# Two norm blocks with statistics per batch and one product for scores and transpose, and the first combination moved into the block of the second modulation

## The chip, the cores and the metric

The kernel runs on one core of one Trainium2 chip. TensorE is PE in the profile, VectorE is DVE, ScalarE is ACT, GpSimd is POOL, and SyncE is SP, which issues most transfers. Every time is device time in microseconds (us) unless marked ns. The metric is the median time of a run of the whole kernel.

## The reference, cut to what matters

Two transformer layers with adaptive layer norm work on x of 16 batches, 512 rows and 128 columns. Each layer normalises, attends, adds, normalises again, runs a mixture of 8 experts and adds:

```python
mod = (_silu(L0_c) @ L0_wmod).reshape(16, 6, 1, -1)
sa, ca, ga, sb, cb, gb = (mod[:, 0], ..., mod[:, 5])
h = _layernorm(x, axis=-1) * (1 + ca) + sa
x = x + ga * _L0_attn_ref(h, ...)
h = _layernorm(x, axis=-1) * (1 + cb) + sb      # first norm block ("h0")
x = x + gb * _L0_ffn_ref(h, ...)                # combination of two experts' rows per token
mod = (_silu(L1_c) @ L1_wmod).reshape(16, 6, 1, -1)   # second modulation ("m1")
...
h = _layernorm(x, axis=-1) * (1 + cb) + sb      # second norm block ("h1")
x = x + gb * _L1_ffn_ref(h, ...)
```

The expert layers need two things of h: the router's 8 scores of each row, and the rows themselves in memory, since rows are later gathered by token.

## The kernel before, in words

The work is a sequence of blocks, and all engines meet at the end of each. x stays in the on-chip tile `X`, 128 partitions by 64 row groups (4 to a batch) by 128 columns. The order within a block is written out by hand for each engine, with semaphores.

**Norm block** (`hidden_rows`, lines 746 to 876, called once for each layer). First the statistics of all 64 row groups: 64 `bn_stats` (L798), 64 `bn_aggr` (L802) and an addition (L805) on DVE, then one power on POOL over 128x64 (L790), which makes the reciprocal deviations. Only then does a loop over the 16 batches begin, two batches to a turn of the loop, so that buffers alternate. For each batch DVE copies the two columns of the modulation (L816) and writes normalised rows (L819, 4 instructions); PE transposes them (L873); ACT scales and shifts on the way out of PSUM into `hT2` (L844); PE multiplies `hT2` by the gate's 8 columns (L858) and transposes `hT2` back (L865); DVE copies the 32 scores to `SC` (L810), ACT copies the rows to `hn2` (L838), and SP writes them to memory (L778). PE runs one batch behind: transposes of batch b, then scores and transposes back of batch b-1.

**Combination** (lines 1270 to 1325). Each token's two expert rows come back from memory, 256 KB for each of the two in a batch, through a ring of 4 (L1285, issued by SP and by ACT). DVE does all the arithmetic of a batch in a chain: times the first weight (L1311, 4 instructions), plus the second row times the second weight (L1316, 4), times the gate row gb (L1321), plus `X` (L1324). It waits for its own result after each of these.

**Second modulation** (`modulation`, lines 95 to 198, called at L1330 in a block of its own). It loads c and its weights, sets up a 16x2048 table on POOL (L126, L131), applies Silu (L139), multiplies (L179, L180, L183), evicts (L142, L143, L147), clamps two gates in a chain of eight small DVE instructions (L166 to L169, then L173), and spreads one gate over all partitions (L195, L156).

Of the kernel before, what the change touches and what calls it, by code (L numbers as in the profile page):

```python
# [16 lines left out]
P = 128  # L17
B, S, D = 16, 512, 128
NT = S // P
E = 8  # L20
# [36 lines left out]
def adaln_two_layers(nc, I, out):  # L57
    ctx = ExitStack()
    with ctx:
# [35 lines left out]
        def modulation(tag, c_in, w_in, first, gates, gb_rows=None):  # L95
# [12 lines left out]
            with nc.Block() as block:  # L108
                @block.sync
                def _(sp):  # L110
                    sp.dma_start(cT[:, :], c_in).then_inc(s_in, 16)
                    sp.dma_start(wmod[:, :], w_in).then_inc(s_in, 16)
                    if first:
                        for b in range(B):
                            sp.dma_start(X[:, b * NT:(b + 1) * NT, :],
                                         I["x"][b].rearrange("(i p) d -> p i d", p=P)).then_inc(s_rows_x, 16)
                        sp.wait_ge(s_rows_x, 16 * B)

                @block.gpsimd
                def _(pool):  # L120
# [13 lines left out]
                    pool.memset(rstd[:, 0:1], 0.0).then_inc(s_cst, 1)  # L134

                @block.scalar
                def _(act):
                    act.wait_ge(s_in, 16 * 2)
# [7 lines left out]
                    for n in range(4):  # L146
                        act.activation(modT[:, n, :], bank[2][:, 32 * n:32 * n + B], ACT.Copy,  # L147
                                       bias=1.0 if n % 2 == 0 else 0.0).then_inc(s_cp, 1)
                    act.wait_ge(s_bc, 1)
                    act.activation(modT[:, 4, :], bank[5][:, 0:B], ACT.Copy)  # L150

                    for g in range(len(gates)):
                        for q in range(4):
# [3 lines left out]
                                           bank[3 + n % 2], ACT.Copy).then_inc(s_out, 1)  # L157

                @block.vector
                def _(dve):  # L160
                    ch = Chain(dve, s_dve, 8)

# [9 lines left out]
                    if gb_rows is not None:  # L172
                        nc.vector.tensor_copy(gb_rows[:, :], modN[:, GB * D:(GB + 1) * D])  # L173

# [537 lines left out]
        gbB = sb(ctx, "gbB", [P, B, D])  # L712
        identb = sb(ctx, "identb", [P, P], BF16)
# [32 lines left out]
        def hidden_rows(tag, gate_in, rows, SC):  # L746

            s_in, s_st, s_var, s_rstd, s_norm, s_xt, s_h, s_sc, s_bk, s_hn, s_ev = (
                sem(f"{tag}_{n}") for n in ("in", "st", "var", "rstd", "norm", "xt", "h", "sc", "bk", "hn", "ev"))
            s_out = [sem(f"{tag}_out{n}") for n in range(2)]  # L750
            ALL = B * NT
            with ExitStack() as mem:
                gateT = sb(mem, f"gate_{tag}", [P, E])
                bnA = sb(mem, f"bn_{tag}", [P, ALL, 6])
                mvA = sb(mem, f"mv_{tag}", [P, ALL, 2])
                rsA = sb(mem, f"rstd_{tag}", [P, ALL])
# [3 lines left out]
                hn2 = sb(mem, f"hn_{tag}", [P, 2, NT, D])  # L760

                def run(eng, step, tail):

                    for b in range(2):
                        step(eng, b, b, True)
                    with eng.Fori(1, B // 2) as k:
                        for par in range(2):
                            step(eng, 2 * k + par, par, False)
                    tail(eng)

                with nc.Block() as block:
                    @block.sync
                    def _(sp):
                        sp.dma_start(gateT[:, :], gate_in).then_inc(s_in, 16)

                        def step(sp, b, par, first):
                            sp.wait_ge(s_hn, b + 1)
                            sp.dma_start(rows[bass.ds(b * S, S), :].rearrange("(i p) d -> p i d", p=P), hn2[:, par, :, :])\  # L778
# [9 lines left out]
                    def _(pool):  # L788
                        pool.wait_ge(s_var, 1)
                        pool.tensor_tensor(rsA[:, :], mvA[:, :, 1], half[:, 0:1].broadcast_to([P, ALL]), ALU.pow).then_inc(s_rstd, 1)  # L790

                    @block.vector
                    def _(dve):
                        def row(n):
                            return X[:, bass.ds(n, 1), :].rearrange("p o d -> p (o d)")

                        for n in range(ALL):
                            nc.vector.bn_stats(bnA[:, n, :], X[:, n, :])  # L798
                        nc.vector.tensor_copy(mod2[:, 0, :], modT[:, 2:4, 0]).then_inc(s_st, 1)
                        dve.wait_ge(s_st, 1)  # L800
                        for n in range(ALL):
                            nc.vector.bn_aggr(mvA[:, n, :], bnA[:, n, :])  # L802
                        nc.vector.tensor_copy(mod2[:, 0, :], modT[:, 2:4, 0]).then_inc(s_st, 1)
                        dve.wait_ge(s_st, 2)
                        nc.vector.tensor_scalar(mvA[:, :, 1], mvA[:, :, 1], LN_EPS, None, ALU.add).then_inc(s_var, 1)  # L805
                        dve.wait_ge(s_rstd, 1)

                        def scores_out(b, par):
                            dve.wait_ge(s_sc, b + 1)
                            nc.vector.tensor_copy(SC[:, bass.ds(b * NT, NT), :],  # L810
                                                  bank[2 + par][:, 0:NT * E].rearrange("p (i e) -> p i e", i=NT)).then_inc(s_ev, 1)

                        def step(dve, b, par, first):
# [3 lines left out]
                            for i in range(NT):  # L817
                                n = b * NT + i
                                last = nc.vector.tensor_scalar(  # L819
                                    xn2[:, par, i, :], row(n), mvA[:, bass.ds(n, 1), 0], rsA[:, bass.ds(n, 1)],  # L820
                                    ALU.subtract, ALU.mult)
                            last.then_inc(s_norm, 1)
                            if not first:
# [9 lines left out]
                    def _(act):  # L833
                        def natural_out(b, par, first):
# [3 lines left out]
                            act.activation(hn2[:, par, :, :].rearrange("p i d -> p (i d)"), bank[4 + par], ACT.Copy).then_inc(s_hn, 1)  # L838

                        def step(act, b, par, first):  # L840
# [11 lines left out]
                    def _(pe):  # L852
                        def back(b, par, first):
                            pe.wait_ge(s_h, b + 1)
                            if not first:
                                pe.wait_ge(s_ev, b - 1)
                            for i in range(NT):
                                last = nc.tensor.matmul(bank[2 + par][:, i * E:(i + 1) * E], hT2[:, par, i * P:(i + 1) * P],  # L858
                                                        gateT[:, :], start=True, stop=True)
                            last.then_inc(s_sc, 1)  # L860
                            if not first:
                                pe.wait_ge(s_hn, b - 1)
                            for i in range(NT):
                                cols = slice(i * P, (i + 1) * P)
                                last = nc.tensor.transpose(bank[4 + par][:, cols], hT2[:, par, cols], ident[:, :])  # L865
                            last.then_inc(s_bk, 1)

                        def step(pe, b, par, first):
# [9 lines left out]
                        pe.wait_ge(s_in, 16)  # L878
                        run(pe, step, lambda pe: back(B - 1, 1, False))
# [13 lines left out]
        with ExitStack() as mem:  # L893
# [6 lines left out]
            with ExitStack() as route:  # L900
# [31 lines left out]
                OH = 8  # L932
# [338 lines left out]
            with ExitStack() as work:  # L1271
# [3 lines left out]
                s_use, s_add = (sem(f"c0_{n}") for n in ("use", "add"))  # L1275
                s_g = [sem(f"c0_g{n}") for n in range(2 * RING)]
                LINKS = 3
                pairs = ffn0[DUMP:DUMP + 2 * B * S, :].rearrange("(n p) d -> p n d", p=P)

                def load(eng, k):  # L1280

                    def fetch(b, par, first):
                        if not first:
                            eng.wait_ge(s_use, b - RING + 1)
                        eng.dma_start(yg[:, par, k * NT:(k + 1) * NT, :], pairs[:, bass.ds(k * ALL + b * NT, NT), :])\  # L1285
                            .then_inc(s_g[2 * par + k], 16)

                    for par in range(RING):
                        fetch(par, par, True)
                    with eng.Fori(1, B // RING) as q:  # L1290
                        for par in range(RING):
                            fetch(q * RING + par, par, False)

                with nc.Block() as block:
                    @block.sync
                    def _(sp):
                        load(sp, 0)

                    @block.scalar
                    def _(act):  # L1300
                        load(act, 1)

                    @block.vector
                    def _(dve):
                        with dve.Fori(0, B // RING) as q:
                            for par in range(RING):
                                b = q * RING + par
                                ch = Chain(dve, s_add, LINKS, b)
                                dve.wait_ge(s_g[2 * par], 16 * (q + 1))
                                for i in range(NT):  # L1310
                                    last = nc.vector.tensor_scalar(acc[:, par, i, :], yg[:, par, i, :],  # L1311
                                                                   gates[:, 0, bass.ds(b * NT + i, 1)], None, ALU.mult)
                                ch(last)
                                dve.wait_ge(s_g[2 * par + 1], 16 * (q + 1))
                                for i in range(NT):
                                    last = nc.vector.scalar_tensor_tensor(out=acc[:, par, i, :], in0=yg[:, par, NT + i, :],  # L1316
                                                                          scalar=gates[:, 1, bass.ds(b * NT + i, 1)],
# [934 lines left out]
```

## Time and profile before

| what | value |
|---|---|
| three runs | 3632.35, 3629.88 and 3633.06 us, median 3632.35 |
| the profiled execution | 3627.16 us, of which 3625.4 are the span of the trace |
| mean granted clock of PE | 0.914 of full speed |
| busy share of the span | PE 85%, DVE 70%, ACT 55%, POOL 35% |

The span is what the trace covers. In a busy share an engine counts while an instruction of its own runs, so a share says nothing on who waits for whom in one block. The granted clock of PE stands at either 0.50 (1.2 GHz) or 1.00 (2.4 GHz); a value between is a mean over time.

### The profile page before, as it was taken

To read this page: it belongs to the slowest core of one execution; us is meant where nothing else is said; L and a number is where in the kernel's file an instruction comes from. 1 tells how busy PE (TensorE), PEld (TensorE's weight loads), DVE (VectorE), ACT (ScalarE), POOL (GpSimd) and SP (SyncE) were. 2 spreads that over 40 slices of the span, in tenths; PEclk is the share of its full clock that TensorE was granted. 3 is DMA by queue.
4 is the path that set the end of the run, shared out by engine and by line. 5 is a ranking of instruction groups with operands and counts; after the bars stand their busy time and mean duration, and the time that the engine had idled before them with its cause. 6 is when DMAs were issued, how large, how long until landed. Compare 5 with 4: busy or idle time off the path is not lost. (4 is left out here: it accounts for less than half of the span.)

```text
span 3625.4 us, 75145 instructions
## 1 busy us (share of the span) xinstructions
PE 3070.9 (85%) x23455; PEld 2444.0 (67%) x23456; DVE 2546.0 (70%) x7131; ACT 2009.6 (55%) x4933; POOL 1259.1 (35%) x1520
## 2 busy tenths in 40 slices
PE   5999999999999766999933888888888789638998
PEld 3777777777777554899932676676676677537777
DVE  4999999999999749333354787788787777443444
ACT  3777777777777420455512666676676666213443
POOL 0000000000000011677722676676666667115340
PEclk9999999999999857999965999999999999558999
DMA  3110000000000030111130000000000000111111
GB/s 89 31 30 30 30 30 30 30 30 30 30 28 29 25 107 1 41 47 47 46 100 21 2 2 2 2 1 2 2 2 2 2 1 2 38 62 35 39 38 30
DMA packets 97794, 103.49 MB, mean 29 GB/s; under 512 B 22801, under 2 KB 73105, under 8 KB 96929
## 3 DMA queue, kind: packets, MB, share of 16 engines
q1 hardware_dynamic: 76272, 69.89, 6.3%
q0 software_dynamic: 12832, 26.31, 2.6%
q10 hardware_dynamic: 8448, 4.20, 0.4%
q8 instruction: 137, 2.24, 0.3%
q14 instruction: 105, 0.85, 0.1%
HBM read 78.32 MB, written 22.02 MB: 28 GB/s over the span
## 5 line engine op out<-in xcount | busy, mean ns | idle before, releaser
L553 ACT ACTIVATE PN<-duo,nmax 128x512 f32<-128x512 f32 (+3 forms) x1024 | 526.9, 526 | 296.4 <-DVE nmax L437 293.4
L1591 DVE TENSOR_SCALAR PT<-duo 128x384 int32<-128x384 int32 (+1 forms) x768 | 413.5, 592 | 226.1 <-PE duo L1780 219.3
L437 DVE CUSTOM_DVE_ANT_0 duo<-duo,maskW 128x512 f32<-128x512 f32 (+3 forms) x1024 | 474.8, 514 | 20.8 <-PE duo L619 20.6
L1668 ACT ACTIVATE PT<-PT 128x384 f32<-128x384 f32 (+1 forms) x768 | 374.3, 558 | 155.7 <-DVE PT L1591 155.7
L230 POOL TENSOR_TENSOR rstd<-mv,half 128x4 f32<-128x4 f32 x32 | 32.5, 1014 | 1076.2 <-DVE mv L214 1076.1
L618 PE MATMUL duo<-KH,QS 128*128 128x256 f32 (+2 forms) x1024 | 386.0, 388 | 6.6 <-DVE QS L426 3.1
L633 PE MATMUL duo<-ident,PN 128*128 128x128 f32 x2560 | 348.8, 275 | 1.3 <-DVE PT L460 1.3
L633 PEld LDWEIGHTS duo<-ident,PN 128*128 128x128 f32 x2560 | 288.7, 141 | 68.1 <-issue 45.7
L460 DVE COPY PT<-duo 128x512 f32<-128x512 f32 x384 | 261.7, 682 | 79.0 <-PE duo L633 77.9
L619 PE MATMUL duo<-KL,QS 128*128 128x256 f32 (+2 forms) x1024 | 316.1, 325 | 0.0
L1489 POOL TENSOR_TENSOR PT<-PT,Dg 128x256 f32<-128x256 f32 x256 | 197.0, 770 | 321.2 <-ACT PT L1668 318.2
L645 PE MATMUL duo<-PT,V 128*64 128x512 f32 (+3 forms) x2048 | 303.9, 439 | 0.5 <-DVE OT L455 0.5
L1450 POOL TENSOR_TENSOR QS<-QG,hm 128x512 fp32r<-128x512 f32 x256 | 273.5, 1069 | 17.0 <-DVE QG L1523 17.0
L1780 PE MATMUL duo<-QS,KG 128*128 128x256 f32 (+2 forms) x1024 | 247.7, 361 | 16.5 <-POOL QS L1450 13.2
L618 PEld LDWEIGHTS duo<-KH,QS 128*128 128x128 f32 x1024 | 193.4, 189 | 71.1 <-issue 23.9
L645 PEld LDWEIGHTS duo<-PT,V 128*64 128x64 f32 x2048 | 126.8, 136 | 150.3 <-issue 149.0
L1736 PE MATMUL duo<-gp,selg 128*128 128x128 bf16 x1024 | 194.1, 225 | 27.6 <-ACT Dg L1663 20.3
L1751 PE MATMUL duo<-PT,U 128*32 128x128 f32 x2048 | 140.3, 279 | 89.7 <-DVE U L1574 89.7
L619 PEld LDWEIGHTS duo<-KL,QS 128*128 128x128 f32 x1024 | 194.2, 190 | 32.6 <-issue 22.5
L553 ACT ACTIVATION_READ_ACCUMULATOR PN<-duo,nmax 128x1 f32 x1024 | 207.6, 203 | 0.0
L1780 PEld LDWEIGHTS duo<-QS,KG 128*128 128x128 f32 x1024 | 179.8, 200 | 37.9 <-issue 16.7
L1757 PE MATMUL duo<-PT,Vd 128*32 128x128 f32 x3072 | 205.1, 285 | 0.0
(374 smaller groups left out, 7720.0 us busy)
## 6 DMA issues: line engine op xcount, KB each, us to landing
RS<-recd SPq DMA_DIRECT2D x256, 128.0 KB, 2.9
rows<-hn_h SPq DMA_DIRECT2D x32, 256.0 KB, 2.3
W<-in_w SPq DMA_DIRECT2D x3, 1792.0 KB, 12.3
X<-in_x SPq DMA_DIRECT2D x16, 256.0 KB, 5.4
yg<-ffn SPq DMA_DIRECT2D x16, 256.0 KB, 3.7
yg<-ffn ACTq DMA_DIRECT2D x16, 256.0 KB, 4.1
Y<-in_w SPq DMA_DIRECT2D x2, 2048.0 KB, 10.0
out<-X SPq DMA_DIRECT2D x16, 256.0 KB, 2.3
```

The lines of the kernel that those rows point to most:

```text
L437: ins = nc.vector.tensor_tensor_reduce(out=tile, in0=tile, in1=maskW[:, (NT - 1 - i) * P:S], scale=-1.0, scalar=-MASKED, op0=ALU.add, op1= ...
L460: nc.vector.tensor_copy(unit_target(p, u), unit_source(p, u)).then_inc(s_td, 1)
L553: ins = act.activation(PN[:, h % 4, pc:pc + (i + 1) * P], bank[(3 * h + k) % SRING][:, c:c + (i + 1) * P], ACT.Exp, bias=nmax[:, h % 2, i: ...
L618: nc.tensor.matmul(dst, q, KH[:, h, 0:w], start=True, stop=False)
L619: last = nc.tensor.matmul(dst, q, KL[:, h, 0:w], start=False, stop=True)
L633: last = nc.tensor.transpose(unit_bank(p, u)[:, m * P:(m + 1) * P], PN[:, (2 * p + hh) % 4, c:c + P], ident[:, :])
L645: last = nc.tensor.matmul(O[64 * hh:64 * hh + 64, j * P:S], V0[:, j, (2 * p + hh) % H0, :], PT[:, p % 2, hh, c:c + S - j * P], start=(j == ...
L1450: pool.tensor_tensor(QS[:, h % QRING, :], QG[par][:, h // HG1, :].bitcast(F32), hm[:, 0, r:r + 1].broadcast_to([P, S]), ALU.mult).then_inc ...
L1591: nc.vector.tensor_scalar(PT[:, h % PRING, c:c + w].bitcast(I32), bank[(3 * h + k) % SRING][:, m:m + w].bitcast(I32), 0x7FFFFFFF, None, AL ...
L1668: act.activation(pt, pt, ACT.Square, bias=POW_EPS * QUARTER, scale=QUARTER).then_inc(s_p, 1)
L1757: last = nc.tensor.matmul(EARLY[r:r + 32, i * P:(i + 1) * P], Vds[par][:, (n * H1 + h) * VW:(n * H1 + h) * VW + 32], PT[:, h % PRING, c:c ...
L1780: last = nc.tensor.matmul(bank[(3 * h + k) % SRING][:, 2 * P * m:2 * P * m + S - t], KG[par][:, gg, j * P:(j + 1) * P], QS[:, h % QRING, t:S],
```

## The change

In `hidden_rows` the tiles for statistics hold two batches in place of all. DVE computes the sums of batch b+1 before the rows of batch b, and the moments of batch b+1 after them; POOL computes a power of 128x4 for each batch. The identity matrix and the gate's columns stand side by side in `IG` (128x136), so one product of `hT2` with `IG` gives both the rows and the scores; ACT evicts 136 columns for each row group into `hn2`, and DVE copies the scores from there.

The combination becomes four functions that `modulation` calls inside its own block: SP's loads, ACT's multiplication by the first weight, DVE's second product and final addition, and POOL's multiplication by gb. A ring of one-hot tiles in the routing shrinks from 8 to 6, and `gaB` and `gbN` are allocated earlier.

```diff
 def modulation(tag, c_in, w_in, first, gates, gb_rows=None,
+               loads=None, scaled=None, sums=None, gated=None):
   # sync: after the loads of c and of the weights
+        loads(sp)
   # gpsimd: after the 16x2048 table
+        gated(pool)
   # scalar
+        scaled(act, 0, 3)         # ahead of Silu
         ...
+        scaled(act, 3, 10)        # after the evictions into modT (L147)
         ...
+        scaled(act, 10, B)        # after the gate's evictions (L156)
   # vector
+        sums(dve, 0, 4)           # ahead of the chain of eight
         ...
+        sums(dve, 4, B)
 # hidden_rows, vector
-  for n in range(ALL): bn_stats(bnA[:, n, :], X[:, n, :])
-  for n in range(ALL): bn_aggr(mvA[:, n, :], bnA[:, n, :])
...
+  def moments(b, par, first):
+      dve.wait_ge(s_st, b + 1)
+      if not first:
+          dve.wait_ge(s_h, b - 1)
+      tensor_copy(mod2[:, par, :], modT[:, 2:4, bass.ds(b, 1)])
+      for i in range(NT): last = bn_aggr(mv2[:, par, i, :], bn2[:, par, i, :])
+      last.then_inc(s_ag, 1)
+      dve.wait_ge(s_ag, b + 1)
+      tensor_scalar(mv2[:, par, :, 1], mv2[:, par, :, 1], LN_EPS, None, ALU.add).then_inc(s_var, 1)
+  def scores_out(b, par):
+      dve.wait_ge(s_hn, b + 1)
+      tensor_copy(SC[:, bass.ds(b * NT, NT), :], hn2[:, par, :, P:W]).then_inc(s_ev, 1)
+  def step(dve, b, par, first, final):
+      if not final: sums(b + 1, 1 - par)
+      rows_in(b, par, first)        # waits for POOL's power (s_rstd) of batch b
+      if not final: moments(b + 1, 1 - par, first and b == 0)
+      if not first: scores_out(b - 2, par)
 # hidden_rows, tensor: back
-  matmul(bank[2 + par][:, i * E:(i + 1) * E], hT2[:, par, i * P:(i + 1) * P], gateT[:, :])
-  transpose(bank[4 + par][:, cols], hT2[:, par, cols], ident[:, :])
+  matmul(duo[1 + par][:, i // 2, (i % 2) * W:(i % 2 + 1) * W],
+         hT2[:, par, i * P:(i + 1) * P], IG[:, :])
 # combination
+  def loads(sp):
+      for b in range(B):
+          if b >= RING: sp.wait_ge(s_use, b - RING + 1)
+          for k in range(2): sp.dma_start(yg[:, par, k * NT:(k + 1) * NT, :], pairs[...])
+  def scaled(act, lo, hi):
+      for b in range(lo, hi):
+          if b >= RING: act.wait_ge(s_sum, b - RING + 1)
+          for i in range(NT):
+              last = act.activation(acc[:, par, i, :], yg[:, par, i, :], ACT.Copy, scale=gates[...])
+          last.then_inc(s_one, 1)
+  def sums(dve, lo, hi):
+      for b in range(lo, hi):
+          dve.wait_ge(s_one, b + 1)
+          for i in range(NT):
+              last = scalar_tensor_tensor(out=acc[...], in0=yg[...], scalar=gates[...], in1=acc[...])
+          last.then_inc(s_use, 1)
+          if b: residual(b - 1)     # waits s_gb, then X = X + acc of that batch
+      if hi == B: residual(B - 1)
+  def gated(pool):
+      for b in range(B):
+          pool.wait_ge(s_use, b + 1)
+          pool.tensor_tensor(a, a, gbB[:, b:b + 1, :].broadcast_to([P, NT, D]), ALU.mult).then_inc(s_gb, 1)
-  modulation("m1", I["c1"], I["wmod1"], False, [(GA, gaB)], gbN)
+  modulation("m1", I["c1"], I["wmod1"], False, [(GA, gaB)], gbN, loads, scaled, sums, gated)
```

## Rows read from the trace of the kernel before

**Rows 1.** By stretch: us, busy PE, PEld, DVE, ACT, POOL, clock, DMA, GB/s.

```profile
1255.20:1283.10 27.90, 0.00 (x0) 0.00 (x0) 17.15 (x132) 0.00 (x0) 10.52 (x1) 0.50 0.00 1
1283.10:1341.50 58.40, 53.52 (x256) 52.60 (x256) 23.35 (x96) 21.99 (x32) 0.03 (x1) 0.50 0.23 72
...
1854.70:1924.20 69.50, 0.00 (x0) 0.00 (x0) 54.30 (x160) 0.00 (x0) 0.01 (x1) 0.50 0.43 121
1924.20:1942.50 18.30, 11.86 (x45) 9.21 (x45) 2.19 (x9) 4.05 (x12) 3.90 (x4) 0.50 0.08 22
3093.50:3179.80 86.30, 53.53 (x256) 52.60 (x256) 40.49 (x227) 21.99 (x32) 10.53 (x1) 0.50 0.16 49
```

**Rows 2.** Timeline, first norm block before its loop: start, us, instruction, [idle, releaser].

```profile
1272.51 10.52 POOL L790 TENSOR_TENSOR rstd_h<-mv_h,half 128x64 f32<-128x64 f32 x1 [23.26 <-DVE mv_h L805]
```

**Rows 3.** Timeline, one batch of the first norm block's loop, and its last eviction.

```profile
1312.11 1.06 PE L873 MATMUL duo<-ident,xn_h 128*128 128x128 f32 x4
...
1312.96 1.71 PE L858 MATMUL duo<-gate_h,hT_h 128*128 128x8 f32 x8
...
1314.53 1.09 PE L865 MATMUL duo<-ident,hT_h 128*128 128x128 f32 x4
1314.85 0.19 DVE L810 COPY SC<-duo 128x32 f32 x1 [1.41 <-PE duo L858]
1315.00 0.17 DVE L816 COPY mod_h<-modT 128x2 f32 x1
...
1315.41 1.06 PE L873 MATMUL duo<-ident,xn_h 128*128 128x128 f32 x4
...
1337.95 0.60 ACT L838 ACTIVATE hn_h<-duo 128x512 f32<-128x512 f32 x1 [1.77 <-PE duo L865]
```

**Rows 4.** By stretch, in the routing, where L1086 multiplies 128x128 by 128x136.

```profile
1395.00:1400.00 5.00, 4.92 (x21) 4.92 (x22) 5.00 (x24) 0.00 (x0) 0.00 (x0) 0.50 0.01 2
```

**Rows 5.** Timeline, norm of one batch ahead of the first attention.

```profile
59.01 0.87 DVE L208 BATCH_NORM_STATS2 bn<-X 128x6 f32<-128x128 f32 x4 [1.27 <-POOL maskW L519]
...
60.40 0.17 DVE L214 TENSOR_SCALAR mv<-mv 128x4 f32<-128x4 f32 x1
60.65 1.05 POOL L230 TENSOR_TENSOR rstd<-mv,half 128x4 f32<-128x4 f32 x1 [1.68 <-DVE mv L214]
61.74 1.11 DVE L220 TENSOR_SCALAR xn<-X,mv,rstd 128x128 f32<-128x128 f32 x4 [1.17 <-POOL rstd L230]
```

**Rows 6.** Timeline, combination: its first batch and its last instruction.

```profile
1858.35 0.87 DVE L1311 TENSOR_SCALAR acc<-yg,gates 128x128 f32<-128x128 f32 x4 [17.82 <-DMA yg<-ffn]
1859.38 1.14 DVE L1316 SCALAR_TENSOR_TENSOR acc<-yg,gates,acc 128x128 f32<-128x128 f32 x4 [0.16 <-DVE acc L1311]
...
1922.23 0.69 DVE L1324 TENSOR_TENSOR X<-X,acc 128x512 f32 x1
```

**Rows 7.** Timeline, second modulation: Silu and the evictions into `modT`.

```profile
1927.90 0.22 ACT L139 ACTIVATE sT_m<-cT_m 128x16 f32<-128x16 f32 x1 [82.67 <-DMA wmod_m<-in_wmod]
...
1932.96 0.41 ACT L147 ACTIVATE modT<-duo 128x16 f32<-128x16 f32 x4 [0.97 <-PE duo L183]
```

**Rows 8.** Timeline, POOL and DVE together in the routing; a POOL product at 3090.

```profile
1363.60 7.75 POOL L963 TENSOR_TENSOR W1l<-W,W1h 128x3584 fp32r<-128x3584 f32 x1 [19.35 <-ACT W1h L971]
...
1364.07 7.82 DVE L1007 TENSOR_TENSOR rx<-rx,rb 128x512 f32<-128x512 f32 x1 [2.28 <-ACT rx L969]
...
3090.58 1.26 POOL L1472 TENSOR_TENSOR ytmp<-ytmp,gaB 128x512 f32<-128x512 f32 x1 [10.79 <-DVE ytmp L1581]
```

**Rows 9.** Timeline, second attention's start: a DVE copy beside POOL's memsets.

```profile
1943.47 1.22 DVE L210 COPY modb<-modT 128x2 f32<-128x2 f32 x1
...
1944.07 0.60 POOL L1424 MEMSET U<- 128x599 f32 x1
```

**Rows 10.** DMA issues by line of the page: count, KB each, median us to landing.

```profile
rows<-hn_h SPq DMA_DIRECT2D x32, 256.0 KB, 2.3
```

More of the change, by code:

```diff
@@ L92, in adaln_two_layers, with modulation @@
         hT = sb(ctx, "hT", [P, S])
-        def modulation(tag, c_in, w_in, first, gates, gb_rows=None):
+        def modulation(tag, c_in, w_in, first, gates, gb_rows=None, loads=None, scaled=None, sums=None, gated=None):
             s_in, s_silu, s_rows, s_cp, s_cols, s_dve, s_bc, s_out, s_cst, s_chain = (
@@ L117, in _ @@
                         sp.wait_ge(s_rows_x, 16 * B)
+                    if loads is not None:
+                        loads(sp)
                 @block.gpsimd
@@ L161, in _ @@
                     ch = Chain(dve, s_dve, 8)
+                    if sums is not None:
+                        sums(dve, 0, 4)
                     dve.wait_ge(s_cp, 1)
@@ L795, in row, with sums @@
                             return X[:, bass.ds(n, 1), :].rearrange("p o d -> p (o d)")
[L797 to L813, printed above, removed]
+                        def sums(b, par):
+                            for i in range(NT):
+                                last = nc.vector.bn_stats(bn2[:, par, i, :], row(b * NT + i))
+                            last.then_inc(s_st, 1)
+                        def moments(b, par, first):
+                            dve.wait_ge(s_st, b + 1)
                             if not first:
@@ L855, in back, with step @@
                             if not first:
[L856 to L861, printed above, removed]
                                 pe.wait_ge(s_hn, b - 1)
                             for i in range(NT):
-                                cols = slice(i * P, (i + 1) * P)
-                                last = nc.tensor.transpose(bank[4 + par][:, cols], hT2[:, par, cols], ident[:, :])
+                                last = nc.tensor.matmul(duo[1 + par][:, i // 2, (i % 2) * W:(i % 2 + 1) * W],
+                                                        hT2[:, par, i * P:(i + 1) * P], IG[:, :], start=True, stop=True)
                             last.then_inc(s_bk, 1)
-                        def step(pe, b, par, first):
+                        def step(pe, b, par, first, final):
                             pe.wait_ge(s_norm, b + 1)
@@ L1274, in adaln_two_layers @@
                 acc = sb(work, "acc", [P, RING, NT, D])
-                s_use, s_add = (sem(f"c0_{n}") for n in ("use", "add"))
+                s_one, s_use, s_gb, s_sum = (sem(f"c0_{n}") for n in ("one", "use", "gb", "sum"))
                 s_g = [sem(f"c0_g{n}") for n in range(2 * RING)]
-                LINKS = 3
                 pairs = ffn0[DUMP:DUMP + 2 * B * S, :].rearrange("(n p) d -> p n d", p=P)
[L1280 to L1317, printed above, removed]
-                                                                          in1=acc[:, par, i, :], op0=ALU.mult, op1=ALU.add)
-                                last.then_inc(s_use, 1)
-                                dve.wait_ge(s_use, b + 1)
-                                ch(nc.vector.tensor_tensor(acc[:, par, :, :], acc[:, par, :, :],
-                                                           gbB[:, bass.ds(b, 1), :].broadcast_to([P, NT, D]), ALU.mult))
-                                xb = X[:, bass.ds(b * NT, NT), :]
-                                ch(nc.vector.tensor_tensor(xb, xb, acc[:, par, :, :], ALU.add))
-                                ch.end()
```

103 lines of the change are left out of this document (77 added, 26 removed).

## The prediction

> **What bounds the kernel now.** I read the busy time by stretch first, then the timelines of the three stages that the change touches, and then looked elsewhere in the trace for the operations that these stages don't have yet.
>
> The stretches [rows 1] show two norm blocks and the combination with the modulation behind it. The first norm block has a part of 27.9 us in which PE and ACT do nothing and DVE works 17.2 of it: the statistics of all batches. Of the rest, 10.5 are one power on POOL, before which nobody else can go on [rows 2]. Then comes a loop of 58.4 us in which PE is busy 53.5 at the lower clock, 0.50, and DVE only 23.4. The second norm block is the same again, 86.3 us. So each block has a serial front, bound by DVE and POOL, and a loop bound by PE. Its period is read off PE [rows 3]: 0.85 from the transposes to the score products, 1.57 to the transposes back, 0.88 to the next transposes, 3.30 us in all, with no idle time listed at any of the three.
>
> The combination takes 69.5 us, with DVE busy 54.3 and PE, ACT and POOL at nothing [rows 1]. From its first to its last instruction [rows 6] it is 64.6 us, 4.04 to a batch, a chain on DVE alone. The modulation then takes 18.3 us in which DVE works 2.2, so combination and modulation together are 87.8 us.
>
> **The norm blocks, part by part.** The front goes: what stays is one batch's. That one batch is shown [rows 5]: sums from 59.01, addition of epsilon at 60.40, POOL's power of 128x4 from 60.65 for 1.05, rows at 61.74. Lead: 2.73 us in place of 27.9. In it also fall the new copy of the identity into `IG` and the gate's load; if they were late, it would cost about one landing, 2.3 us [rows 10], once in a block.
>
> Then 15 steps. PE's share: the product with 136 columns isn't in this block, but the routing has 128x128 by 128x136 at the same clock: 21 instructions in 5.00 us, 0.238 each, two to a product [rows 4]. Four products are 1.90 us, where scores and transposes back took 2.45 [rows 3]. With 0.87 for the first transposes PE's step would be 2.77 us; at the higher clock less.
>
> DVE's step is now a ring through POOL. From the start of the rows: 1.11 for the rows, and 0.52 for the modulation's copy and the moments, which lie between the sums' end at 59.88 and the addition at 60.40, so the addition starts about 1.6 us in. From the addition to the next rows are 1.34 us in the row (60.40 to 61.74) if nothing else is in between [rows 5]. In between stands DVE's own work: the copy of the scores and the next sums, 0.15 (the pitch from one such copy to the next instruction [rows 3]) and 0.9, so 1.2 with the addition's own issue; it fits beneath POOL, if the copy isn't held. The lower bound is therefore 1.6 + 1.34 = 2.95. The copy can delay POOL by its 0.19, and each second step holds the loop's branch, some 0.3 us that the idle before L816 shows only as part of PE's wait; I take 3.2 as the mean. 15 steps make 48.0.
>
> Tail: from the last rows to the end. 1.25 for rows and wake-up, 0.87 for transposes, the product of batch 14 and that of 15 at 1.90 each, 0.3 until the last result is seen, 0.62 for the eviction (0.60 with 512 columns; now 544), and 2.95 to the end of the stage, as before (1337.95 + 0.60 to 1341.5). Sum 9.8.
>
> One block: 2.73 + 48.0 + 9.8 = 60.5 in place of 86.3, a gain of 25.8; two blocks 51.6. Of it 25 are the front and hardly 1 the cheaper product.
>
> The smaller one-hot ring costs nothing: where PE runs at the lower clock, DVE makes 12 pairs in 5 us and PE takes 10.5 [rows 4], so the lag grows by 1.5, and a ring of 6 holds that. If the low clock lasted through all 128 pairs, the price would be (0.476 - 0.417) x 128 = 7.6 us in either ring.
>
> **The combination, part by part.** DVE loses the first product (0.87) and the gate's product (0.69, the size of L1324); ACT takes the one, below 3.1 even at four times the 0.60 that L838 needs for 512 columns, and POOL the other. POOL's price is shown: a product of 128x512 with a broadcast gate takes 1.26 [rows 8]. DVE keeps 1.14 + 0.69 = 1.83 a batch [rows 6].
>
> If POOL and DVE overlapped freely, the step would be DVE's, 1.95 with two wake-ups. The routing shows that they don't: a DVE product of two on-chip tensors, 128x512, the shape of L1324, took 7.82 us when it was issued 0.5 us into a POOL product of 7.75, and ended when that ended [rows 8]. Both DVE instructions that remain read two on-chip tensors, and so does POOL's. So I add them: 1.14 + 0.69 + 1.26 = 3.09, say 3.1 a batch. The bounds are 1.95 and 3.1 plus wake-ups, 3.4.
>
> Lead: the first rows were there 3.65 us after the block's start (1854.7 to 1858.35) [rows 6], and c with its weights took 3.7 (1924.2 to 1927.9) [rows 7]. SP now issues these ahead of the rows, so first rows land between 3.65 and 7.35; with ACT's product behind them I put DVE's start at 5.5. ACT goes away after three batches for the modulation, 5.5 us from Silu to the last of `modT` [rows 7]; it is back by about 14.5, its next product lies at 15.5, and DVE wants it at 5.5 + 3 x 3.1 = 14.8: a stall of 0.7. DVE's chain of eight is 2.2 [rows 1]. PE's part and the spreading of the gate lie beneath, since ACT is ahead by up to three batches of 3.1 when it leaves again. SP's later loads wait for DVE's use four batches back, 12 us for a landing of about 4, so they're hidden.
>
> Sum: 5.5 + 0.7 + 2.2 + 15 x 3.1 + 3.9 for the last batch (1.14, 0.69, 1.26, 0.69 and a wake-up) + 1.3 for the block's end (1922.92 to 1924.2 before) = 60.1 in place of 87.8, a gain of 27.7.
>
> **The sum.** 51.6 + 27.7 = 79.3. The profiled execution took 3627.2, so it would take 3547.9. The median of the runs shown is 5.2 above that execution; I forecast 3553 for the median.
>
> **Rivals.** *The score copy falls behind POOL.* Before, the copy of the scores came out of PSUM; now it reads and writes on-chip tiles, right where POOL's power begins. A copy of that kind, 128x2, took 1.22 us beside POOL's memsets, against 0.17 alone [rows 9, 3]. If POOL starts first, the copy waits out the power and the sums follow it: 1.30 + 0.15 + 0.9 + 0.2 = 2.55 from the addition to the next rows instead of 1.6, a step of 4.2. In all 30 steps that costs 30 us (3583), in half of them 15 (3568). For it: the copy also waits for ACT's eviction, which by the sums above comes 4.9 us after the rows of its batch, and the copy of that batch is wanted 3.2 + 1.8 = 5.0 after them, a near tie. Against: DVE needed only 0.15 from one small instruction to the next with a wait between [rows 3], and POOL came 0.25 after the addition's start [rows 5]. The Trainium skill's page "SBUF — State Buffer", section "Who interferes with whom", says that a DVE copy in a two-port mode and a GpSimd instruction exclude each other and that the one issued first holds the shared ports to its end. By that rule the tie decides at each step; the trace agrees as far as the 1.22 goes.
>
> *POOL and DVE overlap in the combination after all.* For it: the 7.82 is one row, of a tensor product, not of the four short ones. Then the step is 1.95: 11 steps behind the chain gain 1.15 each and some 2 around it, 15 us more, 3538.
>
> *The rows' transfer becomes the bound, and the kernel is slower.* `hn2` now has rows of 136 columns, so what SP writes is no longer one stretch to a partition. An eviction waits for the landing two batches back, so a step is at least half of landing plus 0.6. Landing is 2.3 now [rows 10]. To lose all 79 us and 7 more, the 30 steps need 2.9 us more each, 6.1, a landing of 11.6. In the loop the DMA engines are busy 0.23 [rows 1]. I give it 3 in 100.
>
> **How the numbers follow.** The measurement can tell 0.2%, 7 us, from no change. The forecast, 3545 to 3563 by its own bounds (steps of 2.95 to 3.4 in the norm blocks, lead and wake-ups in the combination): 52 in 100. The copy behind POOL, in part or in all steps: 24. Overlap in the combination: 15. Slower: 3. No change, by several of these at once: 2. Something else on the faster side: 4. The range 3535 to 3582 takes in the forecast, most of the first rival and most of the second. Faster 0.95, same 0.02, slower 0.03.
>
> **What would show it.** In the norm blocks: rows about 3 us after the stage begins, no long power, a step of 3.2 read from row to row, PE with idle time before its transposes, released by DVE; a copy of scores of over 1 us would be the first rival. In the combination: 3.1 a batch, with DVE's products or residual sums stretched to over 1 us beside POOL's, and the table of the modulation in the same stretch. The forecast fails if a step of either ring is off by half a microsecond: that is 15 us in the norm blocks and 8 in the combination.

## The result and the profile after

The changed kernel takes 3543.74 us, median of four runs (3537.84 to 3548.48); the kernel before took 3631.11 beside it. The ratio is 0.976, 95% interval 0.9743 to 0.9776: faster. The profiled execution took 3537.84, its span 3536.1 (before 3627.16 and 3625.4).

By stretch, the changed kernel; columns as in [rows 1]. The stretches are the first norm block, the combination with the second modulation, the second attention stage and the second norm block:

```profile
1253.90:1307.50 53.60, 28.35 (x192) 24.73 (x192) 42.02 (x240) 22.43 (x32) 16.44 (x18) 0.88 0.27 79
...
1820.60:1876.10 55.50, 12.20 (x45) 9.29 (x45) 42.27 (x89) 23.24 (x76) 29.87 (x19) 0.50 0.58 159
1876.10:3037.00 1160.90, 949.70 (x10304) 776.65 (x10304) 873.25 (x1872) 730.81 (x1425) 759.39 (x930) 0.93 0.01 2
3037.00:3090.50 53.50, 27.67 (x192) 24.06 (x192) 41.64 (x240) 22.43 (x32) 16.43 (x17) 0.90 0.26 79
```

The norm blocks fall from 86.3 to 53.6 and 53.5, the combination with its modulation from 87.8 to 55.5: 97.8 us where the prediction had 79.3. The attention stage between them, in which the change touches nothing, grew by 9.9; the same stretch of the kernel before:

```profile
1942.50:3093.50 1151.00, 950.17 (x10304) 776.34 (x10304) 873.61 (x1872) 731.20 (x1425) 759.08 (x930) 0.94 0.01 2
```

PE, DVE, ACT and POOL are busy there for the same time as before, so the 9.9 us are idle time of all of them. The routing with the first layer's experts took 513.1 (513.2 before), the rest behind the second norm block 445.6 as before, and what lies ahead of the first block 1.3 less. The span is 89.3 shorter. The profiled execution is the fastest of the changed kernel's four, 5.9 below their median.

The timeline of the changed kernel in the first norm block: its start, the rise of the clock, and one step. The lines answer to [rows 2, 3, 5].

```profile
1253.93 0.87 DVE L822 BATCH_NORM_STATS2 bn_h<-X 128x6 f32<-128x128 f32 x4 [8.04 <-PEq L72]
...
1256.62 1.11 DVE L841 TENSOR_SCALAR xn_h<-X,mv_h,rstd_h 128x128 f32<-128x128 f32 x4 [0.36 <-POOL rstd_h L811]
...
1261.50 2.02 PE L895 MATMUL duo<-ig_h,hT_h 128*128 128x136 f32 x8
...
1266.44 0.66 PE L904 MATMUL duo<-ident,xn_h 128*128 128x128 f32 x4 [0.15 <-DVE xn_h L841]
1266.94 1.09 PE L895 MATMUL duo<-ig_h,hT_h 128*128 128x136 f32 x8
...
1288.77 1.11 DVE L841 TENSOR_SCALAR xn_h<-X,mv_h,rstd_h 128x128 f32 x4
...
1288.98 0.62 ACT L874 ACTIVATE hn_h<-duo 128x544 f32<-128x544 f32 x1 [0.21 <-PE duo L895]
...
1289.94 0.66 PE L904 MATMUL duo<-ident,xn_h 128*128 128x128 f32 x4 [1.14 <-DVE xn_h L841]
1290.28 0.17 DVE L834 TENSOR_SCALAR mv_h<-mv_h 128x4 f32<-128x4 f32 x1
1290.41 0.18 DVE L847 COPY SC<-hn_h 128x32 f32 x1
1290.43 1.09 PE L895 MATMUL duo<-ig_h,hT_h 128*128 128x136 f32 x8
1290.53 1.01 POOL L811 TENSOR_TENSOR rstd_h<-mv_h,half 128x4 f32<-128x4 f32 x1 [1.79 <-DVE mv_h L834]
...
1290.92 0.87 DVE L822 BATCH_NORM_STATS2 bn_h<-X 128x6 f32 x4 [0.33 <-issue]
1291.78 1.12 DVE L841 TENSOR_SCALAR xn_h<-X,mv_h,rstd_h 128x128 f32 x4
```

The long power is gone; rows come 2.69 us after the start. From rows to rows are 3.01 us here and 2.80 in the steps without the loop's branch (the 0.33 of "issue"): 2.905 on average over 15 steps. The addition starts 1.51 after the rows, the copy of the scores ahead of POOL's power, and the next rows 1.50 (without the branch 1.29) after the addition. What the reader should not miss is PE: the same eight matmuls took 2.02 us at 1261.50 and 1.09 at 1266.94. In between, at 1265.83, 11.9 us into the block, the granted clock rose from 0.50 to 1.00, where it stays nearly to the end of the block. In the kernel before it was 0.50 throughout [rows 1].

The timeline of the changed kernel in the combination: the stall, the first of DVE's chain, and one step. The lines answer to [rows 6].

```profile
1836.99 1.14 DVE L1342 SCALAR_TENSOR_TENSOR acc<-yg,gates,acc 128x128 f32<-128x128 f32 x4 [3.60 <-ACT acc L1327]
...
1838.65 1.28 DVE L178 TENSOR_SCALAR modS_m<-modN_m 16x128 f32<-16x128 f32 x1
...
1845.83 0.68 DVE L1335 TENSOR_TENSOR X<-X,acc 128x512 f32<-128x512 f32 x1
...
1845.98 1.65 POOL L1355 TENSOR_TENSOR acc<-acc,gbB 128x512 f32<-128x512 f32 x1 [1.02 <-DVE acc L1342]
1846.43 2.14 DVE L1342 SCALAR_TENSOR_TENSOR acc<-yg,gates,acc 128x128 f32<-128x128 f32 x4
...
1848.49 0.68 DVE L1335 TENSOR_TENSOR X<-X,acc 128x512 f32<-128x512 f32 x1
```

A step is 2.66 us, and DVE and POOL seem to take turns: POOL's product, 1.26 alone, lists 1.65, as if it first waited for the residual sum (the addition to `X`), and DVE's four products list 2.14 instead of 1.14, the first of them up to 1.36 where 0.34 is the median, as if it ended only with POOL's. An experiment below tests this. At 1836.99 DVE had waited 3.60 us for ACT.

The attention stage: PE's first products behind its loop's turn, grouped by line (busy, mean ns | idle just before them, and what ended most of it), before and after.

```profile
L1780 PE MATMUL duo<-QS,KG 128*128 128x256 f32 (+2 forms) x1024 | 247.7, 361 | 16.5 <-POOL QS L1450 13.2 <-issue 2.9
```

```profile
L1809 PE MATMUL duo<-QS,KG 128*128 128x256 f32 (+2 forms) x1024 | 246.6, 360 | 32.5 <-issue 32.2
```

Six times, once a turn of the loop, PE stands idle for 5.2 to 6.1 us instead of 2.4 to 2.9. The first of the six, before and after:

```profile
2192.98 1.53 PE L1780 MATMUL duo<-QS,KG 128*128 128x512 f32 x4 [2.81 <-POOL QS L1450]
```

```profile
2129.12 1.54 PE L1809 MATMUL duo<-QS,KG 128*128 128x512 f32 x4 [5.25 <-issue]
```

In the new gaps two register instructions of the loop's body are done, and then nothing is issued for 2.7 to 3.3 us although nothing is waited for. These gaps are 16.0 us longer in all. The stage grew by less, since the kernel before has stops of its own somewhat further on in the body, 1.1 to 1.5 us at each turn and 7.3 in all, that the changed kernel doesn't have.

### The profile page after: what moved, and what is told of

Its sections match the earlier page's. It is cut to its first block and busy times, and to the rows that moved or that the text cites. A ratio compares the mean times of both kernels' runs of the same rounds, so it can differ in the third digit from the quotient of the medians.

```text
span 3536.1 us, 74642 instructions
## 1 busy us (share of the span) xinstructions
PE 3020.1 (85%) x23326; PEld 2387.9 (68%) x23328; DVE 2536.2 (72%) x7077; ACT 2029.4 (57%) x4997; POOL 1297.3 (37%) x1568
```

## The experiments

Theories. For the gains: the prediction's rings, with smaller terms. Rivals: the one product on PE is worth much more than the prediction's "hardly 1", and DVE and POOL are held by latencies and not by each other. For the loss: the instructions of the attention loop lie at an unlucky place in TensorE's program; rival: something else of the change, as where the combination's buffers lie.

**Each half alone.** Norm blocks alone (the parts of the diff in `hidden_rows`):

> Only the two norm blocks are changed; combination and modulation are those of the kernel before. By the rows of the changed kernel each block gives back 32.7 us, so 65 us in all (ratio 0.982). By the prediction's own terms it would be 51.6 us (0.986). The 10 us lost in the second attention stage have two explanations. If the code of its loop lies differently for the engines because instructions ahead of it were added or taken away, this kernel, with other instructions ahead of it than either, shows its own idle time at the turn of that loop, somewhere between 0 and 10 us in all, and TensorE's idle at the turn may be 2.5 or 5 to 6 us. If the loss comes from where the buffers of the combination and modulation lie, the turn here is as before, 2.4 to 2.9 us, since those buffers are as before.

Combination and modulation alone, with the one-hot ring of 6:

> Only the combination with the second modulation in its block is changed, with the one-hot ring of 6; the norm blocks are those of the kernel before. By the rows of the changed kernel it gives back 32.2 us, by the prediction's own terms 27.7 us, either way if the second attention stage takes 1151 us as before. If the loss of 10 us there belongs to this part, the kernel gains 22 us (ratio 0.994) and TensorE idles 5 to 6 us at each turn of that stage's loop; if it belongs to the norm blocks, the gain is 32 us (0.991) and the turn takes 2.4 to 2.9 us. The two kernels of this pair should together give the 89 us of the whole change, except for the attention stage, which need not add up.

Measured: norm blocks alone 3567.00 us, ratio 0.9831 (0.9815 to 0.9848), blocks of 53.7 and 53.5, attention stage 1152.9. Combination alone 3598.62, ratio 0.9915 (0.9898 to 0.9931), 55.9 for its stretch, norm blocks 86.3, attention stage 1153.8. So both gains are their own parts', 65.3 and 31.8, larger than the prediction's terms; and neither half alone makes the attention stage lose more than 3 us. No expectation that gave the loss to one half was right; it takes both.

**The one product undone** (statistics per batch stay):

```diff
-    last = nc.tensor.matmul(duo[1 + par][:, i // 2, (i % 2) * W:(i % 2 + 1) * W], hT2[...], IG[:, :], ...)
+    nc.tensor.matmul(duo[1 + par][..., scores], hT2[...], IG[:, P:W], ...)          # four of these
+    last = nc.tensor.transpose(duo[1 + par][..., rows], hT2[...], ident[:, :])      # then four of these
```

> The changed kernel with one thing undone: the gate's product and the transposes back are separate again, eight instructions for four, into the same places; statistics per batch stay. Theory of the ring: DVE and POOL set the step of 2.9 us and TensorE, at the full clock after some 12 us, has idle time to spare; then each block costs only the longer tail, about 0.5 us, and perhaps 1 us at the low clock ahead of its rise, 1 to 3 us in both blocks. Rival: TensorE stays at the lower clock, as it did with these same instructions in the kernel before, and its 3.3 us are the step; then 15 steps cost 0.4 each, 6 us a block, 12 in all, and TensorE has no idle time before its transposes.

Measured: 3554.00 us, 10 above the changed kernel although its attention stage took 1149.2. The blocks take 64.6 and 65.2, 11.4 more each on average, at a clock of 0.50:

```profile
1257.60:1322.20 64.60, 54.74 (x256) 51.80 (x256) 41.60 (x240) 22.40 (x32) 16.42 (x17) 0.50 0.22 65
```

PE is busy 54.7 of 64.6 and sets the step, 3.5 us in the loop; behind the last rows are 11.1 us instead of 7.3. The rival won: the product that the prediction put at "hardly 1" is worth 11 a block.

**Transposes or instructions?** The same two separate products, but the transposes back made ordinary products with the identity:

```diff
-    last = nc.tensor.transpose(duo[1 + par][..., rows], hT2[...], ident[:, :])
+    last = nc.tensor.matmul(duo[1 + par][..., rows], hT2[...], IG[:, 0:P], start=True, stop=True)
```

> The kernel with two separate products again, with one thing changed: the four transposes back are ordinary products with the identity as the moving operand, 128 columns each, so TensorE does more work than with the transposes, about 3.6 us a step at the lower clock where that kernel has 3.3. If it was the transposes that left TensorE at the lower clock, the granted clock rises some 12 us into each block as in the changed kernel, a step is 2.9 us again, the tail about 7.5, and a block 53.5 to 55 us instead of 64.6. If it was the number of instructions or the wait behind them, the clock stays at 0.50, a step takes 3.7 us or more, and a block 66 to 69 us.

Measured: 3546.15 us, blocks of 58.6 and 62.1. By stretch, the first block up to the clock's rise, and then the next 41 us:

```profile
1257.60:1274.20 16.60, 11.05 (x52) 10.68 (x52) 11.55 (x68) 3.85 (x6) 5.30 (x6) 0.50 0.06 17
1274.20:1315.20 41.00, 32.78 (x270) 30.32 (x270) 30.38 (x172) 18.57 (x27) 11.07 (x11) 1.00 0.32 95
```

More work on PE, and the block is faster by 6.0 and 3.1: the clock rose, after 16.6 us instead of the changed kernel's 11.9, and then the step is 2.8 to 3.2. Before that two steps took 4.5 and 4.8, dearer than the 3.6 expected, and in the second block the clock fell back to 0.50 for 6.8 us, so neither number was met. The direction was: with transposes in their place PE stayed at 0.50 through the block, with products the clock rose. PE was busy for 54.7 of the 64.6 us without a rise and for 11.1 of the 16.6 ahead of one, so the rise didn't go with a busier PE. The Trainium skill's page "TensorE: Matmul & The Clock Gate", section "Part 4: PE-mode transpose", says that a transpose "doesn't count as PE-busy the same way"; these two runs agree with it.

**Scaled rows through PSUM** (combination):

```diff
-    act.activation(acc[:, par, i, :], yg[:, par, i, :], ACT.Copy, scale=...)
+    act.activation(bank[at[b]][:, i * D:(i + 1) * D], yg[:, par, i, :], ACT.Copy, scale=...)
...
-    scalar_tensor_tensor(out=acc[:, par, i, :], in0=yg[...], scalar=..., in1=acc[:, par, i, :], ...)
+    scalar_tensor_tensor(out=acc[:, par, i, :], in0=yg[...], scalar=..., in1=bank[at[b]][:, i * D:(i + 1) * D], ...)
```

SBUF is the memory of this kernel's tiles such as `X`, `yg` and `acc`; PSUM that of PE's results, here `bank` and `duo`. As ACT's rows now lie in banks, ACT waits for DVE's product to have used one (`s_use`) and no longer for a residual sum (`s_sum`).

> The changed kernel with one thing different in the combination: ScalarE writes its scaled rows into PSUM instead of SBUF, and VectorE's second product takes them from there, so it reads only one SBUF tile; POOL's product and the residual sums are as they were. Theory that VectorE and POOL keep each other out when both read two SBUF tiles: the four second products now run beside POOL's product, the first of them no longer shows over 1 us, and the step falls from 2.66 to 1.9 to 2.2 us, 7 to 11 us in all. Rival, that the chain from VectorE to POOL and back sets the step by its latencies: the step stays at 2.6 or more and the time is the same within 2 us. The attention stage behind it may move by a few us either way, as in the changed kernel.

Measured: the stretch takes 51.0 instead of 55.5, 2.28 us a batch. The kernel, 3540.57, hardly shows it, as its attention stage took 1165.8. Its timeline, two batches:

```profile
1845.56 2.89 POOL L1359 TENSOR_TENSOR acc<-acc,gbB 128x512 f32<-128x512 f32 x2 [3.44 <-DVE acc L1346]
...
1846.01 1.10 DVE L1346 SCALAR_TENSOR_TENSOR acc<-yg,gates,duo 128x128 f32<-128x128 f32 x4
1847.24 1.76 DVE L1339 TENSOR_TENSOR X<-X,acc 128x512 f32<-128x512 f32 x1
1848.92 1.11 DVE L1346 SCALAR_TENSOR_TENSOR acc<-yg,gates,duo 128x128 f32<-128x128 f32 x4
```

DVE's products, with one operand from PSUM, take 1.10 beside POOL's running product, where they took 2.14; the residual sum, which still reads two SBUF tiles, is now what POOL holds up in each second batch (1.76 for 0.68). So DVE's 2.14 was exclusion by POOL and not a latency. The Trainium skill's page "SBUF — State Buffer", section "Who interferes with whom", says that a DVE instruction with two SBUF inputs contends with a GpSimd instruction that reads SBUF and that one with at most one, outside the two-port modes, doesn't; the 2.14 and 1.10 agree. The gain, 4.5, was below the 7 to 11 expected, since the residual sum stayed.

**The score copy behind POOL's power.** Two of the next sums are moved ahead of the copy:

```diff
     if not final:
-        sums(b + 1, 1 - par)
+        sums(b + 1, 1 - par, range(2, NT))
     ...
+    sums(b + 2, par, range(2))          # not in the last two batches
     scores_out(b - 2, par)
```

> The changed kernel with one thing moved: in the norm blocks two of the four sums of the batch after next come ahead of the copy of the scores, so that this copy is issued some 0.6 us after the addition of epsilon, when POOL's power of 128x4 is under way, instead of ahead of it. The work is the same. The prediction's rival said that a copy behind POOL's power waits it out: then the copy shows about 0.7 to 0.9 us, the last two sums follow it, rows come 1.75 to 1.9 us after the addition instead of 1.3, a step is 3.4 instead of 2.9, and the two blocks cost 13 to 18 us more. If the copy runs beside the power, it shows 0.15 to 0.2 us, and the time stays that of the changed kernel within 2 us.

Measured: blocks of 54.0 and 54.2, with steps of 2.92 and 3.01 by turns where the changed kernel has 2.80 and 3.01. (The kernel's 3549.76 holds an attention stage of 1166.7.) One step of its timeline:

```profile
1287.39 0.17 DVE L835 TENSOR_SCALAR mv_h<-mv_h 128x4 f32<-128x4 f32 x1
...
1287.52 0.49 DVE L822 BATCH_NORM_STATS2 bn_h<-X 128x6 f32 x2
...
1287.64 1.01 POOL L811 TENSOR_TENSOR rstd_h<-mv_h,half 128x4 f32<-128x4 f32 x1 [2.00 <-DVE mv_h L835]
...
1287.92 0.17 DVE L848 COPY SC<-hn_h 128x32 f32 x1
1288.00 0.48 DVE L822 BATCH_NORM_STATS2 bn_h<-X 128x6 f32 x2
```

The copy stands 0.28 us inside POOL's power and takes 0.17: it isn't held. The prediction's first rival did not occur, and where the edit brings its condition about, the two blocks together take 1.1 us more, not the 13 to 18 expected. By the rule on copies that the prediction cited for it (the Trainium skill's page "SBUF — State Buffer", section "Who interferes with whom") this copy could have been held for the rest of the power; the measured 0.17 decides against it here, and whether it is the copy or the power that escapes the rule, no run tells.

**Where TensorE's code lies.** Eight extra products of two constant tiles on PE at the end of the modulation, whose result nobody reads:

```diff
+    for r in range(8):
+        nc.tensor.matmul(bank[5][:, 2 * P:3 * P], identb[:, :], maskT[:, :], start=True, stop=True)
```

> The changed kernel with eight extra products of two constant 128x128 bf16 tiles on TensorE, into a part of PSUM that nobody reads, behind the gate's products of the second modulation, where TensorE is idle. They take part in nothing; they only move all later code of TensorE by 16 instructions. Theory of placement: in the second attention stage TensorE stops 2.8 us two instructions into its loop's body because what follows lies in a piece of code that has yet to be fetched; moved by 16 instructions, the start of the body lies in one piece with what follows, the stop vanishes at all six turns, a turn takes about 139.9 us instead of 141.6, and the stage 1149 to 1153 us instead of 1160.9: 8 to 11 us faster than the changed kernel. Rival, that the buffers of the combination or the order in which ScalarE and POOL arrive at the turn make the loss: the stop stays, and the time is that of the changed kernel within 2 us.

Measured: 3531.33 us, ratio 0.9731 (0.9715 to 0.9747), 12 below the changed kernel; the stop is gone at all six turns, the stage takes 1153.4, 7.5 less in the profiled executions. Then the exact place, from both sides: nine such products in the kernel before, and one in the changed kernel.

> The kernel before, with none of the change, and nine extra products of two constant 128x128 bf16 tiles on TensorE into a part of PSUM that nobody reads, at the end of the second modulation. Counted in the programs as two instructions to a product or transpose and four to one of f32 operands, the first product of the second attention stage's loop body is TensorE's instruction 5455 in the kernel before, 5473 in the changed one, and 5475 in the kernel with the norm blocks alone, which has no stop there. Nine products move it from 5455 to 5473. Theory of placement: TensorE now stops 2.6 to 3.3 us two instructions into the body at each of six turns, as in the changed kernel, and the stage takes 1158 to 1167 us instead of 1151, with nothing else changed: 7 to 16 us slower than the kernel before, ratio 1.002 to 1.0045. Rival, that something else of the change makes the stop: the stage takes 1150 to 1154 us and the kernel is the same.

> The changed kernel with one such extra product instead of eight, which moves the loop body by two instructions, from 5473 to 5475, where the kernel with the norm blocks alone has it. Theory of placement by the exact position: the stop of 2.8 us at the six turns is gone, as with eight products, and the stage takes 1149 to 1154 us instead of 1161: 7 to 12 us below the changed kernel. Rival, that the eight products helped otherwise (TensorE kept busier ahead of the stage): one product changes nothing, and the stage stays at 1160 to 1167 us.

Measured: the kernel before with nine products takes 3646.28 us against 3630.36, ratio 1.004 (1.0025 to 1.0054), its stage 1163.2; the changed kernel with one takes 3533.69, ratio 0.9731 (0.9715 to 0.9748), its stage 1153.4. PE's line in each, by line as above:

```profile
L1783 PE MATMUL duo<-QS,KG 128*128 128x256 f32 (+2 forms) x1024 | 246.8, 360 | 34.0 <-issue 33.6
```

```profile
L1812 PE MATMUL duo<-QS,KG 128*128 128x256 f32 (+2 forms) x1024 | 249.9, 364 | 16.4 <-POOL QS L1482 16.0
```

All kernels by the number of PE instructions ahead of the body's first product:

| instructions ahead | kernels | stop of 2.6 to 3.4 us at the turns | attention stage, us |
|---|---|---|---|
| 5453 | combination alone | no (0.7 to 1.3 further on) | 1153.8 |
| 5455 | before | no (1.1 to 1.5 further on) | 1151.0 |
| 5473 | after; rows through PSUM; late copy; before with nine products | yes | 1160.9; 1165.8; 1166.7; 1163.2 |
| 5475 | norm blocks alone; after with one product | no | 1152.9; 1153.4 |
| 5489 | after with eight products; all three edits | no | 1153.4; 1148.2 |
| 5521, 5569 | two products; identity products | no | 1149.2; 1149.0 |

Two instructions decide in the changed kernel, and 18 put the stop into one without the change. The norm blocks add 20 instructions and the combination takes away 2, so only both together meet the place. The smaller stops further on are at the same place: counted in records of the trace they stand 18 behind the body's first product in the kernel before and 20 in the combination alone, which makes 5473 in both.

The trace also shows what PE waits for there. Its DMA part lists transfers of instructions by queue (count, MB, share of the 16 engines); in the changed kernel from 2114 to 2130:

```profile
q8 instruction: 3, 0.05, 1.1%
```

At each turn, in all these kernels, two of 16 KB on this queue stand beside the loop's return: one ends 1.4 to 1.7 us before the body's first instruction, the other starts 0.6 to 1.3 after it and ends 1.5 to 2.3 after it. In each kernel that stops, early or further on, PE goes on 1.2 to 1.6 us after the end of the second. So the instructions from 5473 on come with the second transfer, and a body that starts just ahead of that place runs out of instructions at once. The time order is shown at all these turns; that queue 8 carries PE's instructions is read from it.

**Three edits together**: rows through PSUM, eight products on PE, and a fourth batch scaled ahead of the modulation (`scaled(act, 0, 4)`):

> Three edits on the changed kernel: the scaled rows through PSUM as in the run before this set, the eight extra products on TensorE ahead of the second attention stage, and four batches scaled on ScalarE ahead of the modulation instead of three. The first was worth 4.5 us in its stage; the second by the theory of placement 8 to 15, as the run with the rows in PSUM lost 15 there; the third takes a stall of VectorE of 3.6 us, of which 1.2 come back as the modulation begins later, 2 to 3 us. Together 15 to 19 us below the changed kernel, 3522 to 3530. If placement isn't the cause, 3535 to 3540.

Measured: 3518.53 us, ratio 0.9696 (0.968 to 0.9712), 25 below the changed kernel and 3.5 below the range expected, the fastest here. The combination's stretch takes 47.1, so the third edit gave 3.9 and not 2 to 3; the attention stage 1148.2.

## Why the prediction came out as it did

The time, 3543.7, lies 9 below the forecast and inside the range, but that it lies so near is luck: two errors stand behind it and cancel in part. The stages gained 18 us more than the sum, and 10 were lost where the prediction looked for nothing. With the loss taken away by one product on PE the kernel takes 3533.7, just below the range.

| term, us | predicted | measured |
|---|---|---|
| norm block: lead | 2.7 | 2.7 |
| 15 steps | 48.0 (3.2) | 43.6 (2.905) |
| tail | 9.8 | 7.3 |
| combination: lead | 5.5 | 6.1 |
| DVE's stall | 0.7 | 3.6 |
| DVE's chain | 2.2 | 3.5 |
| 15 steps | 46.5 (3.1) | 36.6 (2.44; 2.66 in the last ten) |
| last batch and end | 5.2 | 5.7 |
| second attention stage | 0 | +9.9 |

*The norm step.* The ring through POOL is as described, PE waits for DVE's rows, and one step alone was lengthened by PE: 3.28 us at 1265.29, where the score copy waited for a product begun at the lower clock. Mis-sized were its two terms: the addition came 1.5 and not 1.6 after the rows, the next rows 1.29 and not 1.34 after that, and I had rounded up from the lower bound of 2.95 for the branch and a held copy. The branch cost 0.2 in each second step, the copy nothing. Nor was there the near tie on which its first rival rested: in the step shown ACT had evicted the scores at 1289.60, 0.8 us ahead of the copy. (The prediction's 4.9 and 5.0 us for that tie count from the rows of the batch behind, not of the copy's own.)

*"Hardly 1 the cheaper product."* This step of the prediction failed. It priced PE at the lower clock on both sides, 3.3 against a ring of 3.2, and left "at the higher clock less" without a number. Undone, it cost 11.1 in the first block: 7.3 in the steps, since PE then needs 3.4 on average and the ring 2.9, not 3.2, and 3.8 in the tail, where PE is alone on the path. Of the tail's missing 2.5 some 1.9 have the same cause: at the full clock its last transposes and two products took 2.7 us, where the prediction had 0.87 and twice 1.90.

*The combination.* That POOL's and DVE's times add was right in the last ten steps, and the rival of free overlap, with a step of 1.95, was wrong. The row of 7.82 us from which it was taken did not end with POOL's product, as the prediction says, but 0.54 later, which still fits a wait for POOL. The terms were listed durations, which overlap at their ends. In the step above POOL ends at 1845.98 + 1.65 = 1847.63, so its own 1.26 begin at 1846.37: 0.54 for the residual sum until POOL runs, 1.26 for POOL, 0.86 for the rest of DVE's products up to 1848.49, 2.66 in all, not 3.09. The faster steps had their price next door: DVE wanted its fourth batch at 1833.4, 12.8 into the block and not 14.8, while ACT was later than thought, and the stall was 3.6 instead of 0.7. The chain's first instruction was held by POOL (1.28 for 0.21), which the prediction had put at nothing.

*The rows' transfer* lands in 2.3 us as before, so the rival of a slower kernel had no ground. The ring of 6 cost nothing in the routing, as said.

*What it didn't look for.* Every instruction added to or taken from an engine's program moves all code behind it. The prediction counted instructions as time only, and a later loop paid for their number.

## What to carry to other kernels

Before you price a product on TensorE, look at the granted clock of its stretch and at whether the work there is transposes or products: here one product in place of scores and transposes was worth 11 us a block where its own duration had promised hardly 1. When two engines exclude each other, add the pitches of a row in which they alternate, not the listed durations, and try one operand in PSUM. After any edit compare also the stages that weren't touched, loop turn by loop turn: if an engine stands still just behind a turn with nothing to wait for, one harmless product ahead of the loop may give it back, as it did here, or bring it on, as nine did in the kernel before.

## What the runs showed of the hardware

TensorE stopped for 2.6 to 3.4 us at each turn of a loop, or did not, by the place of the loop's body in its program: two instructions more ahead of it were worth 7.5 us of the stage, 18 instructions 12.2 the other way, with the same work. It went on 1.2 to 1.6 us after the end of a 16 KB transfer of instructions. TensorE's clock stayed at 0.50 through 64.6 us of transposes and gate products, and rose to 1.00 after 16.6 us when products with the identity stood in the place of the transposes back, though they were more work; with four products of 136 columns for scores and transposes together it rose after 11.9. A DVE product with two SBUF operands, issued beside a POOL product of 1.26 us, listed up to 1.36 us instead of 0.34, four of them 2.14 instead of 1.14; with one operand in PSUM the four listed 1.10. A small DVE copy went through beside a POOL power of 1.01 us unhindered, at 0.17.
